# A graph layer and a mixture of experts on one core: the copy of u one chunk later, the rows of group 2 loaded one place earlier

**Trace summary.** One profiled execution on the slowest core, in us unless ns is written; L12 is line 12 of the kernel. 1 busy time (PEld: TensorE's weight loads), 2 busy tenths in 40 slices (PEclk: granted clock), 3 DMA queues, 4 the chain that ended last, 5 costly groups with the idle time before them and its releaser, 6 DMA issues. The chain is left out here.

```text
span 974.0 us, 16331 instructions
## 1 busy us (share of the span) xinstructions
PE 952.8 (98%) x4934; PEld 786.6 (81%) x4935; DVE 808.0 (83%) x1421; ACT 714.0 (73%) x951; POOL 429.3 (44%) x450
## 2 busy tenths in 40 slices
PE   8998999999999999999999999999999999999995
PEld 6777787878787878787878787878787877999995
DVE  6888989898989898989898989888888898657663
ACT  5667787777777777777777777777777777555552
POOL 6883305251515151515152524243434334477754
PEclk9999999999999999999999999999999999999998
DMA  9987998999998989898999999999999987123320
GB/s 355 407 308 260 357 369 334 351 345 356 345 356 343 370 337 364 339 361 337 350 349 363 342 364 344 354 355 363 370 409 375 353 317 282 34 73 100 88 75 27
DMA packets 61817, 299.03 MB, mean 307 GB/s; under 512 B 9145, under 2 KB 19772, under 8 KB 29136
## 3 DMA queue, kind: packets, MB, share of 16 engines
q1 hardware_dynamic: 57312, 289.73, 79.5%
q0 software_dynamic: 4320, 8.53, 2.5%
q10 hardware_dynamic: 144, 0.26, 0.1%
HBM read 289.36 MB, written 9.59 MB: 307 GB/s over the span
## 5 line engine op out<-in xcount | busy, mean ns | idle before, releaser
L538 DVE TENSOR_TENSOR lo<-raw,hi 128x1024 fp32r<-128x1024 f32 x512 | 612.4, 1224 | 80.2 <-ACT hi L386 63.3
L386 ACT CAST hi<-raw 128x1024 fp32r<-128x1024 f32 x512 | 533.1, 1053 | 154.8 <-PE ps L1018 135.7
L1016 PE MATMUL ps<-hi,zh 128*128 128x512 f32 x1024 | 407.9, 398 | 8.3 <-DVE zl L566 6.5
L1018 PE MATMUL ps<-hi,zl 128*128 128x512 f32 x1024 | 399.7, 390 | 0.0
L1017 PE MATMUL ps<-lo,zh 128*128 128x512 f32 x1024 | 399.3, 390 | 0.0
L1016 PEld LDWEIGHTS ps<-hi,zh 128*128 128x128 f32 x1024 | 192.2, 188 | 67.2 <-DVE lo L538 15.0
L1018 PEld LDWEIGHTS ps<-hi,zl 128*128 128x128 f32 x1024 | 192.3, 188 | 41.6
L1017 PEld LDWEIGHTS ps<-lo,zh 128*128 128x128 f32 x1024 | 192.5, 188 | 37.6
L933 POOL TENSOR_TENSOR ms<-st 128x4 f32<-128x4 f32 x32 | 22.2, 695 | 314.0 <-DVE st L545 314.0
L958 POOL DMA_INDIRECT buckets<-rows,slot x64 | 69.1, 1080 | 164.8 <-DVE slot L689 149.5
L949 POOL TENSOR_TENSOR ex<-cst,df 128x32 f32<-128x32 f32 x16 | 99.7, 6230 | 11.0 <-DVE df L656 11.0
(11 more groups left out here) (111 smaller groups left out, 737.1 us busy)
## 6 DMA issues: line engine op xcount, KB each, us to landing
raw<-in_adj SPq DMA_DIRECT2D x255, 1024.0 KB, 6.4
xg<-in_x SPq DMA_DIRECT2D x32, 256.0 KB, 6.4
u<-buckets SPq DMA_DIRECT2D x72, 66.0 KB
hid<-in_xt SPq DMA_DIRECT2D x15, 256.0 KB, 6.0
u<-in_wd SPq DMA_DIRECT2D x4, 512.0 KB, 8.2
out<-o,ids POOLq DMA_INDIRECT x71, 2.3
raw<-in_adj SPq DMA_DIRECT2D x2, 512.0 KB, 6.5
buckets<-rows,slot POOLq DMA_INDIRECT x64
```

Of the source, the lines that this page charges most:

```text
L386: act.copy(hi[:, j % HL, :], raw[:, c % RAW, h, :]).then_inc(hi_done, 1)
L538: nc.vector.tensor_tensor(lo[:, j % HL, :], raw[:, c % RAW, h, :], hi[:, j % HL, :].bitcast(F32), ALU.subtract).then_inc(lo_done, 1)
L1016: nc.tensor.matmul(dst, ah, bh, start=start, stop=False)
L1018: return nc.tensor.matmul(dst, al, bh, start=False, stop=stop)
```

**Starting point.**

- median of 3 runs: 978.73 us (977.24 to 978.86)
- profiled execution, its time / span: 975.8 us / 974.0 us
- TensorE busy: 952.8 us (98%)
- VectorE, ScalarE, GpSimd busy: 83%, 73%, 44%
- TensorE waits before the first matmul of a chunk's half, whole span: 8.3 us, 6.5 of them for `zl`
- granted TensorE clock: 0.996
- mean read and write rate: 307 GB/s

**Task.**

```python
# x: 8192 x 128, adj: 8192 x 8192, all float32
def gnn(features, A, weight, bias):
    agg = jnp.matmul(A, features)
    cat = jnp.concatenate([features, agg], axis=-1)
    return relu(jnp.einsum('nd,df->nf', cat, weight) + bias)

def ffn(x, W1, b1, Wg, bg, Wd, bd):              # HID = 512, 8 experts
    H = gelu(x @ W1 + b1)
    probs = softmax(H @ Wg + bg)
    assign = argmax(probs)
    # each token goes through the one expert it is assigned to, times its probability
    ...

x = x + gnn(layernorm(x), adj, gnn_weight, gnn_bias)
x = x + ffn(layernorm(x), W1, b1, Wg, bg, Wd, bd)
```

**Modification.** In block 0, from chunk 2 on, ScalarE's order per chunk was: round both halves of adj chunk c, write zh of group c, copy u of group c. It is now: round both halves of chunk c, copy u of group c - 1, write zh of group c; the u of the last group follows the loop. The load of the rows of group 2 (256 KB, read by VectorE's statistics) is issued ahead of the load of adj chunk 1 (1 MB), no longer behind it.

```diff
             load_xt(1)
             sp.dma_start(raw[:, 0, 1, :], first_rows[:, 1, :]).then_inc(raw_in[0], 16)
+            load_x(2, 2)
             load_chunk(0, 1)
-            load_x(2, 2)
             load_xt(2)
...
             split_hi(0, 1, [0])
             z_hi(1)
             split_hi(0, 1, [1])
-            u_copy(1)
             for c in range(2, NC):
                 split_hi(0, c)
+                u_copy(c - 1)
                 z_hi(c)
-                u_copy(c)
+            u_copy(NC - 1)
```

**Forecast.** TensorE was taken to bound the kernel nearly everywhere, except for a ScalarE-VectorE loop in block 0. Savings of 3.8 and 2.0 us, together 5.8 us, less 0.3 us, gave 973.2 us, range 971.6 to 976.4 us.

**Effect.** Run time went down by 0.86%.

| | before | after |
|---|---|---|
| median | 978.8 us (977.24 to 979.04, 4 runs) | 969.37 us (967.81 to 969.88, 4 runs) |
| ratio, 95% interval | | 0.9914 (0.9902 to 0.9927) |
| profiled execution: time / span | 975.8 / 974.0 us | 969.88 / 966.2 us |
| TensorE busy | 952.8 us (98%) | 949.1 us (98%) |
| granted TensorE clock | 0.996 | 0.997 |

The kernel is 9.4 us faster, outside the forecast range of 971.6 to 976.4 us and on its fast side. The share of the span in which TensorE was busy did not move.

A forecast was written before the change was run, and what follows sets the result against it.

The forecast's parts named there:

- The feared side effects: Block 0: loads at their limit, roundings waiting for adj, GpSimd's scales too late for zh; 981 us, chance of slower 0.03.
- the slower path that the forecast had named: First 45 us: loads at their limit, earlier roundings wait for late adj chunks; part of the 981 us case, slower 0.03.
- The two terms: Block 0: 12 chunks from chunk 3 save 0.32 us each, 3.8 us; the 2.0 us wait at chunk 15 goes.

**Why the kernel became faster, and why the forecast was too small.**

The main cause is a loop between ScalarE and VectorE in block 0 that the late copy of u opens. Block 0 is the first sixteenth of the work: for each of its 16 chunks of adj ScalarE rounds the data (`hi`), VectorE computes the rest of it (`lo`) and the rest of z (`zl`), and TensorE multiplies. Before, ScalarE copied u of a group as soon as VectorE had written `zl`, and only then rounded the next chunk; VectorE could make the next `lo` and `zl` only behind that rounding. From start to start the copy took 0.48 us, the first rounding 1.09 us and `lo` 2.28 us, and `zl` then 1.11 us: 4.96 us a chunk, and TensorE waited for `zl` before each. With the copy moved alone the kernel took 968.6 us against 978.1 us, the whole gain. With the copy done twice in its old place it took 984.6 us, 6.5 us more, of which the trace shows 6.0 us as a loop that 13 extra copies lengthen by 0.46 us each; done twice in its new place it took 969.45 us, no more than once (969.37 us).

- **The loop was named and timed rightly.** The forecast put it at 4.96 us a chunk; the traces show 5.02 and 5.03 us on average over chunks 2 to 14 (kernel before, and kernel with the load moved alone).
- **TensorE's own pace was mis-sized; this is the step that failed.** The forecast took 2.87 us for the matmuls of a chunk plus 1.89 us for the eight products with the weight, "about 4.67 us" a chunk, and so a gain of 0.32 us a chunk (4.96 less 4.67 would be 0.29 us). Where nothing holds TensorE up a chunk takes 4.46 us, 2.93 us for its matmuls and 1.53 us for the products. The 1.89 us run to the modelled end of the last product, but the next chunk's first matmul starts 1.53 us after the first product. The 0.36 us between are overlap, of which the forecast took off only some 0.1 us. Over chunks 2 to 14 the gain was 6.48 us, 0.54 us a chunk, where 3.8 us had been forecast. The 2.6 us between are enough to put the forecast outside its range: with them it would have been 970.6 us.
- **The same error sat in the waits.** The profile showed waits of 0.25 to 0.30 us before a chunk, which seemed to agree with 0.32 us. They too are counted from the modelled end of the matmul before. The distance from start to start had the truth: 4.99 us against the 4.46 us that the starts in the kernel after show. The Trainium skill, in "Perfetto Trace Analysis", section "Identifying the Most-Contended Engine", says that matmul busy time is a bad measure of TensorE's headroom, since matmuls are pipelined, and that the busy share of weight loads is a better one; the traces agree. The windows from 50 to 60 us, the kernel before first, with the columns length, busy time of each engine, granted clock, DMA share and GB/s:

```profile
50.00:60.00 10.00, 9.46 (x41) 7.33 (x40) 8.36 (x21) 7.00 (x16) 8.57 (x19) 1.00 0.82 296
```

```profile
50.00:60.00 10.00, 10.00 (x47) 8.43 (x46) 9.66 (x22) 8.33 (x18) 9.37 (x20) 1.00 0.97 362
```

  TensorE's matmul row shows 5% idle before (9.46 of 10 us), which in a chunk of 5 us would be 0.27 us; the weight loads show 15% more work in the same time after (8.43 against 7.33 us), and the chunk became 11% shorter.
- **The stop before the last chunk went, as forecast.** That chunk is not preceded by products with the weight, so TensorE had stood still for 1.98 us. From the start of chunk 14 to that of chunk 15 it was 5.00 us and is 2.93 us, 2.07 us less, where 2.0 us had been forecast.
- **The late copy held nothing up, as forecast.** In the kernel after the copy of u that ended at 54.62 us (54.04 and 0.58 us) was the one that the weight products at 57.35 us needed, and TensorE has no idle time before these.
- **The earlier load of group 2's rows cost what was forecast, and that came back; it saved nothing.** With the late copy the first rounding of chunk 1 came 4.98 us behind the very first rounding with the earlier load and 4.38 us without it: 0.6 us later, where 0.65 us had been forecast. From the start of chunk 0 to that of chunk 1 the two kernels with the late copy take 4.98 us with the earlier load and 4.68 us without: 0.3 us later, as forecast. At the first weight product behind chunk 3 they are level (17.60 and 17.65 us behind the start of chunk 0). With this load moved alone the kernel took 978.3 us, ratio 1.0002.
- **The feared side effects came and stayed small.** In the kernel after ScalarE waits for loads of adj (11.3 us in 6 waits over the first 90 us, against 7.0 us in 3; the first load is 6.8 us of the one and 5.1 us of the other) and for GpSimd's scales (1.3 us in 3 waits, against 0.3 us in one). The matmuls of TensorE had no recorded wait for `zl` behind chunk 2, but its weight loads did before chunks 3 and 4 (0.19 and 0.45 us), and chunk 3 to 4 took 4.81 us (27.39 to 32.20), before the pace of 4.46 us was reached. There the slower path that the forecast had named, roundings that wait for late chunks of adj, did set the pace for one chunk, at some 0.35 us (timeline of the kernel after):

```profile
27.46 2.00 ACT L386 CAST hi<-raw 128x1024 fp32r<-128x1024 f32 x2 [1.28 <-DMA raw<-in_adj]
28.54 2.37 DVE L538 TENSOR_TENSOR lo<-raw,hi 128x1024 fp32r<-128x1024 f32 x2 [0.43 <-ACT hi L386]
...
32.19 0.19 PEld L1016 LDWEIGHTS ps<-hi,zh 128*128 128x128 f32 x1 [0.45 <-DVE zl L566]
```

- **The sum.** The two terms make 6.48 + 2.07 = 8.55 us up to the start of the last chunk of block 0; with 3.8 + 2.0 less 0.3 us, taken off for the later blocks, the forecast had 5.5 us. At the copy of the block's sum the kernel after is 8.7 us ahead of the kernel with the load moved alone (83.72 against 92.45 us), and nothing of it was lost later. Between medians the gain is 9.4 us. The rest, some 0.7 us, was not settled. Against the one trace of the kernel with the load moved alone it builds up in the later blocks (8.9 us at 430 us, 9.4 us at 830 us), but against that of the kernel before it does not: that one is 7.8 us behind at the end of block 0 (91.49 against 83.72 us), at 430 us, at 830 us and at the end. So it is no step of the change that these traces show, and it is smaller than the scatter of spans of one kernel (974.3 to 977.2 us in ten runs with the load moved alone). That the profiled executions of before and after differ by 7.8 us only comes in part from the start: in the one of before the first load of adj came early (its first rounding began at 7.54 us, in the five others between 8.93 and 9.75 us), and its chunk 2 began 0.85 us ahead of that of the kernel after.

**What to carry to other kernels.**

Where an engine waits for a late result only to copy something that nobody needs soon, put the copy behind the work that others wait for: look for a circle of waits between two engines whose lengths add up to the period, and count every step in it at its full length. Work out the pace of TensorE from the distance of starts in a stretch where it has no gap, not from busy time or from idle time before a matmul, which are counted from modelled ends. Moving a load in the first chunks is worth little where a later loop or engine sets the pace anyway.

**What the runs showed of the hardware.**

**A stop of 2.4 us was followed by a lower clock.** With the copy doubled in its old place TensorE stood still for 2.43 us before the last chunk of block 0 and had been idle for part of each chunk before. The first matmul behind that stop, and the windows of that kernel around it:

```profile
94.36 0.50 PE L1017 MATMUL ps<-hi,zh 128*128 128x512 f32 x1 [2.43 <-DVE zl L567]
```

```profile
85.00:90.00 5.00, 4.26 (x20) 3.27 (x19) 3.40 (x6) 3.52 (x9) 3.41 (x5) 1.00 0.95 311
90.00:95.00 5.00, 2.57 (x12) 1.75 (x11) 3.40 (x6) 3.52 (x8) 0.00 (x0) 0.99 0.52 182
95.00:100.00 5.00, 5.00 (x17) 3.97 (x16) 3.50 (x3) 3.86 (x5) 0.00 (x0) 0.67 0.66 215
```

The granted clock averaged 0.67 over 95 to 100 us, that is some 3.3 us at 1.2 GHz, the lower level, and the rest at 2.4 GHz. From the start of that chunk (94.36 us) to the copy of the block's sum (99.96 us) it took 5.60 us, where it took 4.26 us before at the full clock (87.23 to 91.49 us): 1.3 us. In the profiled execution of the kernel before the stop of 1.98 us was followed by no such fall. Other executions may have had one. Of the 23 with the copy once in its old place (13 of the kernel before, 10 with the load moved alone) 11 had a mean granted clock of 0.993 to 0.995 and a median span of 976.5 us, and 12 one of 0.996 or 0.997 and 975.3 us. All four with the copy doubled there had 0.993 to 0.995, but only one of the 12 with the late copy. A fall behind the stop in about half of the executions would fit this, and also most of the 0.7 us left open (an estimate from these numbers: 1.2 us in 11 of 23 executions is 0.6 us on average). That is not shown: where in those executions the clock fell no trace here shows.

**A small operation of GpSimd took longer beside VectorE's subtraction, whichever it was.** In the kernel after the first operation of GpSimd's chain took 1.20 us on average over the kernel, before 0.70 us (kernel after, costliest groups, with busy time, mean ns of one, idle time before):

```profile
L933 POOL TENSOR_TENSOR ms<-st 128x4 f32<-128x4 f32 x32 | 38.5, 1202 | 310.9 <-DVE st L545 310.9
```

The chain as a whole did not grow: from 40 to 80 us that first operation took 1.79 us on average and its eight others 0.20 us, but for the last, of 1.01 us; in the kernel before the first took 0.20 us, and three later ones 0.61, 1.06 and 0.81 us. GpSimd was busy for 424.5 us in all, before for 429.3 us. The timeline of the kernel after shows one of 1.96 us beside VectorE's subtraction of two operands, and the next operations, begun behind them, at 0.20 us:

```profile
57.81 2.34 DVE L538 TENSOR_TENSOR lo<-raw,hi 128x1024 fp32r<-128x1024 f32 x2
58.25 1.96 POOL L933 TENSOR_TENSOR ms<-st 128x4 f32<-128x4 f32 x1
...
60.17 0.20 POOL L934 TENSOR_TENSOR md<-st 128x4 f32<-128x4 f32 x1
```

In the kernel before VectorE began the subtraction later behind its statistics, and it met other operations:

```profile
53.67 2.36 DVE L538 TENSOR_TENSOR lo<-raw,hi 128x1024 fp32r<-128x1024 f32 x2 [0.81 <-ACT hi L386]
53.67 1.28 POOL L938 TENSOR_TENSOR ve<-vs,lnc 128x4 f32<-128x4 f32 x1
55.03 1.06 POOL L940 TENSOR_TENSOR md<-md,lnc 128x4 f32<-128x4 f32 x1
```

The Trainium skill, in "SBUF — State Buffer", section "Who interferes with whom", says that a `tensor_tensor` of VectorE with both inputs in SBUF contends with GpSimd's reads; these rows agree with it. TensorE lost nothing by it here.
